# A new order of steps and PSUM banks on every engine, from a new cost table and a weight for nearly every single step

## What was changed

```diff
 COST = {
...
-    "store_parts": [("sp", 0.1), ("hwdge", 0.94), ("keys", 2.2)], "key_rows": [("sp", 0.1), ("hwdge", 1.3)],
-    "load_keys": [("sp", 0.1), ("hwdge", 3.9), ("keys", 2.2)],
-    "split_own": [("pool", 3.35), ("sp", 3.7), ("hwdge", 1.3), ("queries", 2.2)],
-    "own_rows": [("sp", 0.1), ("hwdge", 5)], "max": [("pe", 0.6), ("dve", 1.13)], "row_max": [("dve", 0.5)],
-    "turn_max": [("pe", 0.11), ("act", 0.18), ("sp", 0.1), ("hwdge", 1.2), ("maxima", 2)], "scores": [],
-    "values": [], "norm": [("dve", 2.1)], "gelu": [("act", 1.3)], "wf": [("pe", 1)],
...
+    "store_parts": [("sp", 0.02), ("hwdge", 0.47), ("keys", 1.07)], "key_rows": [("sp", 0.02), ("hwdge", 0.81)],
+    "load_keys": [("sp", 0.08), ("hwdge", 1.34), ("keys", 1.77)],
+    "split_own": [("pool", 4.75), ("sp", 0.6), ("hwdge", 1.73), ("queries", 0.16)],
+    "own_rows": [("sp", 0.14), ("hwdge", 5.55)], "max": [("pe", 0.72), ("dve", 1.24)], "row_max": [("dve", 0.54)],
+    "turn_max": [("pe", 0.17), ("act", 0.02), ("sp", 0.12), ("hwdge", 1.05), ("maxima", 0.23)], "scores": [],
+    "values": [], "norm": [("dve", 2.03)], "gelu": [("act", 0.43)], "wf": [("pe", 1)],
...
-HANDOVER = {"pe": 0.2, "act": 0.17, "dve": 0.15, "pool": 0.2, "sp": 0.2, "hwdge": 0.15, "keys": 0.1, "queries": 0.5, "maxima": 0.4}
+HANDOVER = {"pe": 0.2, "act": 0.17, "dve": 0.2, "pool": 0.25, "sp": 0.8, "hwdge": 0.1, "keys": 2.75, "queries": 3.8, "maxima": 3.4}
...
 SOONER = {
-    "add_stats": 15, "clear": -10, "d_add": 20, "d_hidden": -5, "d_norm": 40, "d_out": 5, "d_turn": -2,
-    "den_turn": 105, "e_k": 60, "e_norm": 13, "e_turn": 10, "f_stats": 40, "g": 40, "gate_up": 20, "gelu": -5,
...
+    "add_stats": -189, "bias_parts": -157, "clear": -175, "d_add": -42, "d_hidden": -329, "d_norm": -285,
+    "d_out": 224, "d_turn": -466, "den": -2, "den_turn": 1077, "down": -37, "e_k": 1903, "e_stats": -215,
...
 SINGLE = {
-    ('x_quant', 0): 100, ('down', 3): 17, ('e_v', 14): -8, ('g', 5): 300, ('out_norm', 5): 8, ('g', 13): 8,
...
+    ('weights', 0): 183, ('weights', 1): 386, ('weights', 2): 50, ('bias_parts'): -1113, ('x_stats', 0): 300,
+    ('x_norm', 0): 8, ('x_quant', 0): -19, ('x_turn', 0): 77, ('hidden', 0): 28, ('gate_up', 1): 280,
...
```

More of the change, by code:

```diff
@@ L73 @@
 COST = {
[L74 to L77, removed]
+    "weights": [("dve", 3.78), ("pe", 0.56), ("act", 0.18)], "bias_parts": [("pool", 1.71)],
+    "less_row": [("pool", 1.75)], "x_stats": [("dve", 0.9), ("pool", 1.26)], "x_norm": [("act", 0.53)],
@@ L78 @@
+    "x_quant": [("dve", 1.8), ("act", 0.43), ("pool", 2.37)], "x_turn": [("pe", 0.37), ("act", 0.19)],
+    "gate_up": [("pe", 1.18), ("act", 0.34)], "hidden": [("dve", 0.99)],
     "h_quant": [("dve", 2.98), ("act", 0.77), ("pool", 4.78)], "h_turn": [("pe", 0.36), ("act", 0.42)],
-    "down": [("pe", 1.28)], "add_stats": [("dve", 1.49), ("pool", 1.15)], "n_norm": [("act", 0.8)],
-    "n_turn": [("pe", 0.11), ("act", 0.16)], "k": [("pe", 1.72), ("act", 1), ("dve", 1.15)], "g": [("pe", 1.72)],
-    "mix_sums": [("act", 0.96), ("pe", 1.5), ("dve", 1.89)], "mix_kv": [("pe", 1.3), ("dve", 1.2)],
@@ L93 @@
-    "load_keys": [("sp", 0.1), ("hwdge", 3.9), ("keys", 2.2)],
-    "split_own": [("pool", 3.35), ("sp", 3.7), ("hwdge", 1.3), ("queries", 2.2)],
-    "own_rows": [("sp", 0.1), ("hwdge", 5)], "max": [("pe", 0.6), ("dve", 1.13)], "row_max": [("dve", 0.5)],
-    "turn_max": [("pe", 0.11), ("act", 0.18), ("sp", 0.1), ("hwdge", 1.2), ("maxima", 2)], "scores": [],
-    "values": [], "norm": [("dve", 2.1)], "gelu": [("act", 1.3)], "wf": [("pe", 1)],
-    "f_stats": [("dve", 0.93), ("pool", 0.75)], "f_add": [("dve", 0.24), ("sp", 1.8)],
+    "down": [("pe", 1.28)], "add_stats": [("dve", 1.49), ("pool", 1.03)], "n_norm": [("act", 0.73)],
@@ new lines @@
+    "n_turn": [("pe", 0.11), ("act", 0.02)], "k": [("pe", 1.9), ("act", 0.74), ("dve", 1.27)], "g": [("pe", 1.72)],
+    "mix_sums": [("act", 0.1), ("pe", 1.72), ("dve", 1.83)], "mix_kv": [("pe", 2.08), ("dve", 0.86)],
+    "mix_out": [("pe", 1.01), ("act", 0.24)], "q": [("pe", 0.86), ("act", 0.63), ("dve", 0.6)],
+    "den": [("pe", 0.98), ("act", 0.46)], "den_turn": [("pe", 0.07), ("dve", 1.19)],
+    "z_turn": [("pe", 0.1), ("act", 0.23)], "z": [("pe", 0.18), ("dve", 0.6)],
+    "out_add": [("pe", 3.7), ("dve", 1.29), ("pool", 1.12)], "out_norm": [("act", 0.88), ("pool", 0.85)],
@@ new lines @@
+    "x1_turn": [("pe", 0.1), ("act", 0.13)], "ff": [("pe", 0.86), ("act", 0.72)],
+    "y_add": [("pe", 1.96), ("dve", 1.3), ("pool", 1.52)], "y_norm": [("act", 0.88), ("pool", 1.98)],
+    "d_norm": [("act", 0.66)], "d_turn": [("pe", 0.06), ("act", 0.28)], "d_hidden": [("pe", 1.72), ("act", 1.91)],
+    "d_out": [("pe", 1.75)], "d_add": [("dve", 0.02)], "e_stats": [("dve", 0.5), ("pool", 1.13)],
+    "e_norm": [("act", 0.92), ("pool", 1.22)], "e_turn": [("pe", 0.24), ("act", 0.34)],
+    "e_k": [("pe", 0.29), ("act", 0.56)], "e_v": [("pe", 1.07), ("act", 0.52)], "split": [("pool", 1.38)],
@@ L99 @@
+    "f_stats": [("dve", 1.9), ("pool", 0.11)], "f_add": [("dve", 0.12), ("sp", 1.5)],
 }
@@ L104 @@
 TABLE_LOAD, CHOICE = 1.3, 0
-HANDOVER = {"pe": 0.2, "act": 0.17, "dve": 0.15, "pool": 0.2, "sp": 0.2, "hwdge": 0.15, "keys": 0.1, "queries": 0.5, "maxima": 0.4}
+HANDOVER = {"pe": 0.2, "act": 0.17, "dve": 0.2, "pool": 0.25, "sp": 0.8, "hwdge": 0.1, "keys": 2.75, "queries": 3.8, "maxima": 3.4}
 SOONER = {
-    "add_stats": 15, "clear": -10, "d_add": 20, "d_hidden": -5, "d_norm": 40, "d_out": 5, "d_turn": -2,
-    "den_turn": 105, "e_k": 60, "e_norm": 13, "e_turn": 10, "f_stats": 40, "g": 40, "gate_up": 20, "gelu": -5,
[L112 to L115, removed]
+    "add_stats": -189, "bias_parts": -157, "clear": -175, "d_add": -42, "d_hidden": -329, "d_norm": -285,
+    "d_out": 224, "d_turn": -466, "den": -2, "den_turn": 1077, "down": -37, "e_k": 1903, "e_stats": -215,
+    "e_turn": -104, "e_v": -43, "f_stats": -20, "ff": 1208, "g": -243, "gate_up": 1283, "h_quant": -40,
+    "h_turn": 1382, "hidden": -30, "key_rows": 70, "less_row": 258, "load_keys": 290, "max": -32, "mix_kv": -917,
+    "mix_out": -80, "mix_sums": 3, "n_turn": 1031, "norm": -630, "out_add": 178, "out_norm": 374, "own_rows": -230,
+    "q": -25, "row_max": 201, "scores": 466, "split": -400, "split_own": -1274, "store_parts": 229, "turn_max": -233,
+    "values": -822, "wf": -707, "x1_turn": 2197, "x_norm": -170, "x_quant": 421, "x_stats": 57, "x_turn": 808,
+    "y_add": 150, "y_norm": 962, "z": 1137, "z_turn": 710,
@@ new lines @@
+    ('x_norm', 0): 8, ('x_quant', 0): -19, ('x_turn', 0): 77, ('hidden', 0): 28, ('gate_up', 1): 280,
+    ('hidden', 1): -430, ('h_quant', 0): 78, ('h_turn', 0): -50, ('h_turn', 1): 2, ('down', 0): -30,
+    ('add_stats', 0): 3, ('less_row', 0): -112, ('n_norm', 0): 479, ('g', 0): -50, ('n_norm', 1): 31,
+    ('n_turn', 1): 21, ('k', 1): -50, ('g', 1): 3, ('x_stats', 1): 8, ('x_norm', 1): 419, ('x_quant', 1): 20,
+    ('hidden', 2): 58, ('hidden', 3): -50, ('h_quant', 1): 247, ('h_turn', 2): -89, ('h_turn', 3): 240,
@@ new lines @@
+    ('down', 1): 549, ('n_norm', 2): -80, ('n_turn', 2): -50, ('k', 2): 112, ('n_turn', 3): 716, ('x_stats', 2): 1,
+    ('x_norm', 2): -50, ('x_quant', 2): 120, ('x_turn', 2): 300, ('gate_up', 4): -396, ('hidden', 4): 405,
+    ('hidden', 5): -1, ('h_quant', 2): 28, ('h_turn', 4): 128, ('h_turn', 5): 50, ('down', 2): -279,
+    ('add_stats', 2): 120, ('less_row', 2): -973, ('n_norm', 5): 70, ('n_turn', 5): -120, ('k', 5): -180,
+    ('g', 5): 117, ('x_stats', 3): 1397, ('x_norm', 3): 509, ('x_quant', 3): -300, ('x_turn', 3): -364,
@@ new lines @@
+    ('gate_up', 6): -13, ('gate_up', 7): -300, ('hidden', 7): -261, ('h_quant', 3): -1, ('h_turn', 6): 9,
+    ('h_turn', 7): -294, ('down', 3): -100, ('n_turn', 6): 50, ('g', 6): -110, ('n_norm', 7): 55, ('k', 7): 70,
+    ('g', 7): 303, ('x_turn', 4): -300, ('gate_up', 8): 110, ('hidden', 8): -370, ('hidden', 9): -11,
+    ('h_quant', 4): 180, ('add_stats', 4): -5, ('n_norm', 8): 20, ('n_norm', 9): -51, ('n_turn', 9): 8,
+    ('g', 9): -360, ('x_stats', 5): 17, ('x_norm', 5): -70, ('x_quant', 5): -125, ('x_turn', 5): 1,
@@ new lines @@
+    ('gate_up', 10): -305, ('hidden', 11): -350, ('h_turn', 10): 427, ('h_turn', 11): -13, ('down', 5): -36,
+    ('add_stats', 5): 3, ('n_turn', 10): -120, ('k', 10): -320, ('g', 10): -57, ('n_norm', 11): -320,
+    ('n_turn', 11): -51, ('k', 11): -50, ('x_stats', 6): 120, ('x_norm', 6): -8, ('x_turn', 6): -20,
+    ('gate_up', 12): -20, ('hidden', 12): -81, ('gate_up', 13): -23, ('hidden', 13): 120, ('h_quant', 6): -180,
+    ('h_turn', 12): -8, ('n_norm', 12): 20, ('n_turn', 12): -483, ('k', 12): 65, ('g', 12): 19, ('n_norm', 13): -20,
@@ new lines @@
+    ('n_turn', 13): 153, ('k', 13): 344, ('g', 13): -20, ('x_stats', 7): -1069, ('x_quant', 7): -121,
+    ('x_turn', 7): 309, ('gate_up', 14): 121, ('hidden', 14): -591, ('gate_up', 15): 574, ('hidden', 15): -50,
```

(71 more changed lines are left out.)

## What the kernel has to compute

```python
x = L0_attn_src                                   # 1 x 2048 x 128
x = x + 0.5 * fp4_ffn(layernorm(x))               # inputs and weights rounded blockwise to FP4; 128 -> 352 -> 128
x = x + linear_attention_block(layernorm(x))      # elu+1 features, 16 heads of 64; then 128 -> 512 -> 128 with gelu
x = x + 0.5 * fp4_ffn(layernorm(x))               # the same weights
x = x + 0.5 * relu_ffn(layernorm(x))              # 128 -> 512 -> 128
x = x + causal_attention_block(layernorm(x))      # softmax, 16 heads, 8 wide keys, 32 wide values; Wf
x = x + 0.5 * relu_ffn(layernorm(x))
```

## Where the time went without the edit

| | |
|---|---|
| time before, median of 3 runs | 488.35 us (487.92 to 507.85) |
| profiled execution, its own time | 489.36 us |
| span of its slowest core | 487.6 us (the cores: 482.8 to 487.6) |
| TensorE matmul busy | 412.8 us (85%) |
| VectorE busy | 331.6 us (68%) |
| GpSimd busy | 280.0 us (57%) |
| ScalarE busy | 274.7 us (56%) |
| mean granted TensorE clock | 0.930 of full |

### Its profile

One profiled execution on the slowest core, in us unless ns is written; L12 is line 12 of the kernel. 1 busy time (PEld: TensorE's weight loads), 2 busy tenths in 40 slices (PEclk: granted clock), 3 DMA queues, 4 the chain that ended last, 5 costly groups with the idle time before them and its releaser, 6 DMA issues.

```text
span 487.6 us, 10868 instructions; the slowest of 8 cores (482.8 to 487.6 us)
## 1 busy us (share of the span) xinstructions
PE 412.8 (85%) x3951; PEld 300.6 (62%) x3951; DVE 331.6 (68%) x843; ACT 274.7 (56%) x588; POOL 280.0 (57%) x555
## 2 busy tenths in 40 slices
PE   0557899999999897999999899898778776699866
PEld 0234555555477776879788788577445255457756
DVE  6977789977447558589989587774543946977131
ACT  2233577666743293686756975766753443286532
POOL 4999987765100235558868869898990643022220
PEclk9996599999999999899999999998997885969997
DMA  7860007000000000000000200040055133000000
GB/s 189 184 152 13 1 12 130 1 1 0 1 2 0 1 1 1 3 0 1 3 0 1 44 3 1 1 97 1 17 110 101 18 86 43 3 3 6 5 3 12
DMA packets 20989, 15.28 MB, mean 31 GB/s; under 512 B 7044, under 2 KB 19660, under 8 KB 20936
## 3 DMA queue, kind: packets, MB, share of 16 engines
q1 hardware_dynamic: 20408, 14.22, 14.3%
q10 hardware_dynamic: 528, 0.36, 0.4%
HBM read 12.32 MB, written 2.10 MB: 30 GB/s over the span
## 4 chain that ended last, share of the span: by engine, by line
PE 46%; POOL 21%; DVE 12%; ACT 6%; DMA 6%; issue 5%; SPq 3%; ACTq 0%; POOLq 0%; DVEq 0%
PE psum L1735 5%; PE psum L2043 5%; PE psum L1722 5%; PE psum L1673 5%; PE psum L1786 4%; DVE arena L1578 4%; PE psum L1873 3%; POOL rs L864 3%; POOL hv L882 3%; POOL hv L886 3%; DMA arena<-scr_key_parts 3%; POOL hv L890 2%; PE psum L1699 2%; PE psum L1857 2%; PE psum L1920 2%
## 5 line engine op out<-in xcount | busy, mean ns | idle before, releaser
L864 POOL TENSOR_TENSOR rs<-ve,mhalf 128x2 f32<-128x2 f32 x56 | 40.0, 715 | 57.4 <-DVE ve L1379 57.4
L1578 DVE TENSOR_REDUCE arena<-psum 128x2 f32<-128x1024 f32 x40 | 46.7, 1218 | 19.7 <-PE psum L1987 14.9
L1024 POOL TENSOR_SCALAR_AFFINE_SELECT arena<-arena 16x32 f32<-16x32 f32 x128 | 21.7, 203 | 55.9 <-ACT arena L1288 55.9
L1288 ACT ACTIVATE arena<-psum 128x1024 f32<-128x1024 f32 (+1 forms) x40 | 33.6, 902 | 33.7 <-PE psum L2020 33.6
L1673 PE MATMUL psum<-WguT,xqT 128*128 128x352 f32 x128 | 50.0, 533 | 2.4 <-ACT xqT L1084 1.5
L2043 PE MATMUL psum<-arena 128*32 128x128 f32 (+7 forms) x768 | 40.9, 260 | 4.2 <-issue 3.7
L882 POOL TENSOR_TENSOR hv<-hv,hm 128x352 f32<-128x352 f32 x32 | 29.5, 945 | 22.2 <-ACT hm L1061 22.1
L2043 PEld LDWEIGHTS psum<-arena 128*32 128x32 f32 x768 | 35.4, 119 | 9.0 <-issue 8.1
L2043 PE MATMUL psum<-arena,ones 128*32 128x128 f32 (+7 forms) x768 | 40.4, 261 | 0.0
L1673 PEld LDWEIGHTS psum<-WguT,xqT 128*128 128x128 f32 x128 | 26.9, 222 | 18.2 <-issue 8.1
L2043 PEld LDWEIGHTS psum<-arena,ones 128*32 128x32 f32 x768 | 34.8, 119 | 1.2 <-issue 1.2
(11 more groups left out here) (188 smaller groups left out, 1077.4 us busy)
## 6 DMA issues: line engine op xcount, KB each, us to landing
scr_key_parts<-arena SPq DMA_DIRECT2D x8, 192.0 KB, 2.9
arena<-scr_key_parts SPq DMA_DIRECT2D x8, 192.0 KB
arena<-in_c_key_rows_dram SPq DMA_DIRECT2D x8, 128.0 KB
arena<-scr_key_parts SPq DMA_DIRECT2D x8, 128.0 KB
arena<-in_L_attn_Wk_dram SPq DMA_DIRECT2D x2, 448.0 KB
arena<-in_L_attn_Wq_dram SPq DMA_DIRECT2D x2, 448.0 KB
arena<-in_L_attn_Wv_dram SPq DMA_DIRECT2D x2, 448.0 KB
X<-in_L_attn_src_dram SPq DMA_DIRECT2D x3, 256.0 KB, 6.4
```

The source lines that it names most:

```text
L864: last = v.tensor_tensor(r, ve[:, u, t:t + tiles], mhalf[:, :].to_broadcast([P, tiles]), ALU.pow)
L1288: v.activation(pr[:, slot(n), :, 0:w], both(("scores", n))[0][:, :, 0:w], ACT.Exp).then_inc(s_p, 1)
L1578: v.tensor_reduce(MXD[:, hf, g, :] if pp == GP else MXP[:, hf, g, pp, :, m], both(("max", hf, g, pp, m))[0], AX_X, ALU.max).then_inc(s_mxd, 1)
```

## On the chip

The edit cost 1.5% of the run time.

The kernel became slower: the ratio of the times is 1.0154, with a 95% interval of 1.0118 to 1.0189, so about 495.9 us against 488.35 us before (488.35 x 1.0154). The medians over all seven runs each, 496.98 us with the change and 504.35 us before, hold executions in which one die was clocked down, which the ratio leaves out. The profiled execution took 492.78 us, with a span of 491.1 us on its slowest core; the other cores lie between 483.1 and 487.0 us.

A forecast was written before the change was run, and what follows sets the result against it. With the work unchanged, only idle time (75 us on TensorE) and the clock could change. 488.35 less 3 (head), 7 (key loading) and 0.5 (tail) gave about 478 us, range 467 to 490.

The forecast's parts named there:

- That the work stays the same, so that only idle time and the clock can change: Whole kernel: same matmuls, reductions and transfers, only in another order and other PSUM banks; TensorE busy 412.8 of 487.6 us.
- That the stretch from 60 to 340 us has little to win: Middle of the kernel: only some 13 us of TensorE idle time left there, so a new order gains little.
- Three microseconds from the head: First 60 us, 27.4 us idle: 9.6 us wait for first quantised weight stays; 3 us regained from first tiles' quantisation.
- Seven microseconds from the loading of the keys: Change from projection to causal attention: 6 of 23.5 us idle regained by filling the load's latency, 1 more from the clock.
- the tail, where 0.5 was forecast: End of the kernel, a chain of maxima, exponentials and sums: the new order may give 0.5 us.
- The way to the slower side, a late step put ahead of ready ones in each round, to 493 us: 16 middle rounds: strictly ordered lists add 0.5 us each, 488.35 + 8 - 3 = 493 us; slower by over 2% had chance 0.15.

## Looking back

### Why the prediction was wrong

The kernel was forecast at 478 us (467 to 490), from ten microseconds of TensorE's idle time regained; it took about 495.9 us, 1.5% more than the 488.35 us before. Two steps failed: the gain of seven microseconds around the loading of the keys, which did not come, and the premise that no instruction gets longer by a new order, which left the main cause of the loss out of the sum.

**The main cause: one meeting of VectorE and GpSimd early in the run.** The new lists put GpSimd's four small bias steps straight ahead of a row subtraction and the hidden quantisation, with no pause between, at the moment when VectorE quantises the inputs of the fifth pair of tiles. Where VectorE's instruction began while the last bias step ran, it waited to the end of eight GpSimd instructions: 7.88 us for one that takes 0.29 us. That hit four of eight cores in one profiled execution and all eight in another; in the first, the four end the projection stage about 5.5 us later than the others (145.4 to 147.3 us against 140.5 to 141.8). One wait added on GpSimd behind the row subtraction, with no step moved, cut the 7.88 to 2.86 us and the ratio to the kernel before from 1.0129 to 1.0039. With the bias steps moved behind the quantisation, the long wait was gone, and the ratio was 1.0033. A hit core can make up part of its delay: in the profile with four hit cores these ended 1.0 us later than the others in the median. But the slowest core sets the time, and it was a hit one in both profiles (491.1 and 495.1 us).

The table of weights has a slip at these steps. Of its 558 weights for single steps (28 before) the one for them, -1113, is keyed `('bias_parts')`, which Python reads as a plain string, while the scheduler looks steps up by tuples, so this weight does nothing. Given the key `('bias_parts',)`, the same scheduler puts the bias steps back behind `("add_stats", 1)`, where they stood before the change; that kernel was not measured.

The Trainium skill, "SBUF — State Buffer", section "Who interferes with whom", says that VectorE in some modes, or with two inputs in SBUF, contends with GpSimd for a shared port pair, and that whoever issues first holds it for the whole instruction. Where VectorE met a row subtraction midway the trace agrees: 0.7 to 1.0 us, to about the end of that instruction. At the last bias step it does not: the wait lasted over eight further instructions, 7.4 to 7.6 us, and the measurement decides. Why that meeting differs from the others, no run here shows; a longer or wider bias step in its place wasn't tried.

**That the work stays the same, so that only idle time and the clock can change: right for TensorE, not for VectorE.** TensorE's busy time was 412.8 us before and 409.8 after. VectorE's rose from 331.6 to 337.4 us with the same instructions, as one of them waited inside its own time. The forecast's sum has no term for that.

**That the stretch from 60 to 340 us has little to win: right, but it was taken for safe.** It was nearly full, 59.6 of 60 us busy from 60 to 120 us, so it had little idle time to take up a wait. TensorE stood 3.63 us for the late VectorE on the slowest core, and the granted clock there, from 60 to 120 us, was 0.96 against 1.00 before.

**Three microseconds from the head: wrong.** The wait for the first quantised weight stayed (9.6 us before, 9.9 after), as the forecast said, but the rest was not regained: idle time in the first 60 us went from 27.4 to 29.7 us. Also without the long wait, with the bias steps moved, the last matmul of the projection stage started at 141.4 us (median of the cores) against 139.1 us before.

**Seven microseconds from the loading of the keys: wrong.** The forecast took the latency of the load for new to the scheduler, as the hand-over behind it goes from 0.1 to 2.75 us. But the old table held it as cost: the parts of `load_keys`, 0.1 + 3.9 + 2.2, and the hand-overs behind them, 0.2 + 0.15 + 0.1, make 6.65 us; in the new table 0.08 + 1.34 + 1.77 and 0.8 + 0.1 + 2.75 make 6.84 us. Only 0.2 us of it was new. TensorE's wait for the key parts did not shrink: as a median over the cores it was 7.2 us before and 7.2 to 8.0 us in the four profiles of the new order, with and without the edits. The wait for the maxima fell from 4.6 to between 3 and 4 us. The granted clock from 400 to 440 us was 0.75 on the slowest core after the change, 0.74 on the one before. Start of the last matmul of a kind, and the time since the one before it, as medians over the eight cores, read from the traces (in the column "changed, measured again" all eight cores had the long wait):

| up to the last matmul of | before | changed, measured again | bias steps moved | one gap added |
|---|---|---|---|---|
| the projection stage | 139.1 | 146.9 | 141.4 | 141.0 |
| the linear attention block's feed-forward output | 180.1 | 183.0 | 182.9 | 181.6 |
| the second FP4 feed-forward output | 41.1 | 40.4 | 40.4 | 40.4 |
| values' projection | 27.5 | 25.3 | 25.1 | 24.1 |
| maxima | 57.7 | 60.4 | 61.5 | 61.7 |
| attention values | 24.1 | 24.2 | 23.6 | 24.3 |
| the end | 14.5 | 11.3 | 11.8 | 11.9 |

Up to the values' projection, around the first loading of keys, 2.2 to 3.4 us were won, and in the tail, where 0.5 was forecast, about 3. But the maxima take 2.7 to 4.0 us more after that, and the linear attention block 1.5 to 2.9 us more. So this order without the long wait is slower than before by 0.3 to 0.4%; which steps of the order cost that was not isolated.

**The way to the slower side, a late step put ahead of ready ones in each round, to 493 us: right in side, wrong in mechanism.** Most of the loss was one collision between two engines, not a small loss in every round; that 493 us lies near the measured time is chance.

### What to carry to other kernels

An order that is chosen engine by engine with fixed costs knows nothing of one engine's instruction that lasts longer because of what runs on another. After any reordering, list the instructions whose time in the trace is far above the same instruction's median, on all cores and not only on the slowest; here that is one of two neighbouring VectorE instructions, and one wait on the other engine takes most of the loss back. Where the metric is the slowest of eight cores, compare all cores' arrival at the same step: two groups some microseconds apart point to an event that hits some of them only.

### What was not expected of the hardware

A VectorE instruction that began during a GpSimd instruction on 4 partitions was not let in at that instruction's end, nor between the eight that followed without a gap, for 7.4 to 7.6 us above its normal time; a gap behind the second of the eight let it in after 2.4 to 2.6 us. One that began midway in a 128x512 GpSimd instruction waited 0.7 to 1.0 us, to about that instruction's end, on six cores with another such instruction following without a gap.
